# Reordering two engine queues around the end of a tile, and more zeroing matmuls on TensorE

**Profile.** One profiled execution on the slowest core, in us unless ns is written; L12 is line 12 of the kernel. 1 busy time (PEld: TensorE's weight loads), 2 busy tenths in 40 slices (PEclk: granted clock), 3 DMA queues, 4 the chain that ended last, 5 costly groups with the idle time before them and its releaser, 6 DMA issues.

```text
span 1200.7 us, 21458 instructions
## 1 busy us (share of the span) xinstructions
PE 1176.4 (98%) x7016; PEld 1027.6 (86%) x7016; DVE 911.1 (76%) x1859; ACT 679.3 (57%) x1466; POOL 579.5 (48%) x629
## 2 busy tenths in 40 slices
PE   6899999999999999999999999999999999999998
PEld 5788888888888888888888888888888888888886
DVE  8867877778877778777778777788777787777874
ACT  7655555654566555556555565555565555655553
POOL 2644455535444545455454545454554445553534
PEclk9999999999999999999999999999999999999999
DMA  5111110111101111101111001111011111011000
GB/s 195 36 44 54 44 54 18 44 52 48 48 20 51 44 52 44 52 17 52 44 52 44 33 37 44 52 44 52 17 52 44 52 44 45 25 44 52 26 35 36
DMA packets 29796, 55.39 MB, mean 46 GB/s; under 512 B 2384, under 2 KB 3024, under 8 KB 29776
## 3 DMA queue, kind: packets, MB, share of 16 engines
q1 hardware_dynamic: 28800, 54.53, 12.5%
q10 hardware_dynamic: 976, 0.60, 0.2%
HBM read 38.35 MB, written 16.78 MB: 46 GB/s over the span
## 4 chain that ended last, share of the span: by engine, by line
PE 72%; DVE 19%; issue 7%; ACT 1%; DVEq 0%; POOL 0%; POOLq 0%; ACTq 0%
PE f_ps L1222 43%; DVE mix L916 8%; PE y_ps L1222 8%; PE s_ps L1460 6%; PE a_ps L1222 4%; DVE act L916 3%; DVE g L1043 3%; PE x_ps L1399 2%; PE f_ps L1256 2%; PE b_ps L1429 2%; DVE xkT_lo L832 2%; DVE ypick L1005 1%; PE a_ps L1394 1%; PE b_ps L1366 1%; PE a_ps L1366 1%
## 5 line engine op out<-in xcount | busy, mean ns | idle before, releaser
L1005 DVE TENSOR_TENSOR ypick<-x_ps,pick 128x256 f32<-128x256 f32 x192 | 80.8, 421 | 210.9 <-PE x_ps L1399 210.8
L419 POOL TENSOR_TENSOR v_lo<-v,v_hi 128x512 fp32r<-128x512 f32 x64 | 82.6, 1291 | 200.7 <-ACT v_hi L528 200.7
L434 POOL TENSOR_TENSOR actT_lo<-act,actT_hi 128x512 fp32r<-128x512 f32 x64 | 92.1, 1440 | 171.5 <-ACT actT_hi L661 170.4
L528 ACT ACTIVATE turn<-a_ps 128x256 f32<-128x256 f32 x192 | 73.1, 381 | 173.7 <-PE a_ps L1394 173.7
L1222 PE MATMUL f_ps<-xkT_hi,wfk_lo 128*128 128x256 f32 x512 | 151.6, 296 | 0.0
L1222 PE MATMUL f_ps<-xkT_lo,wfk_hi 128*128 128x256 f32 x512 | 144.6, 283 | 0.0
L1222 PE MATMUL f_ps<-xkT_hi,wfk_hi 128*128 128x256 f32 x512 | 144.5, 282 | 0.0
L916 DVE SCALAR_TENSOR_TENSOR mix<-xt,rest_mu,mix 128x256 f32<-128x256 f32 x128 | 142.3, 1152 | 0.8 <-ACT mix L528 0.8
L440 POOL TENSOR_TENSOR o<-o,g 128x512 f32<-128x512 f32 x62 | 85.5, 1379 | 98.2 <-DVE o L1056 98.2
L1222 PE MATMUL f_ps<-wr_hi,xrT_lo 128*128 128x512 f32 x256 | 112.6, 440 | 0.0
L1222 PE MATMUL f_ps<-wv_hi,xnT_lo 128*128 128x512 f32 x256 | 108.2, 423 | 4.0 <-DVE g L1043 1.1
(11 more groups left out here) (206 smaller groups left out, 3454.8 us busy)
## 6 DMA issues: line engine op xcount, KB each, us to landing
x_in<-x SPq DMA_DIRECT2D x32, 512.0 KB, 3.3
x_res<-x SPq DMA_DIRECT2D x32, 512.0 KB, 4.1
out<-o SPq DMA_DIRECT2D x64, 256.0 KB, 2.0
stage<-Wv_t SPq DMA_DIRECT2D x2, 512.0 KB, 7.4
g<-Wfk_t SPq DMA_DIRECT2D x2, 512.0 KB, 10.8
x_res<-Wfv_t SPq DMA_DIRECT2D x2, 512.0 KB, 13.8
gate_r<-Wr_t SPq DMA_DIRECT2D x1, 512.0 KB, 11.7
o<-Wr_t SPq DMA_DIRECT2D x1, 512.0 KB, 12.6
```

The lines of the kernel that those rows point to most:

```text
L419: nc.gpsimd.tensor_tensor(v[t.par][1][:, j], v32, v[t.par][0][:, j].bitcast(F32), ALU.subtract).then_inc(v_lo, 1)
L434: nc.gpsimd.tensor_tensor(actT[1][:, half], act32[:, half], actT[0][:, half].bitcast(F32), ALU.subtract).then_inc(act_lo, 1)
L528: return nc.scalar.activation(out_, in_, ACT.Copy, **kw)
L1005: V.tensor_tensor(ypick, x_ps[:, 0:C].unsqueeze(1).to_broadcast([P, 2, C]), pick[:, i - 1], ALU.mult).then_inc(picked, 1)
```

**Timings so far.**

| what | value |
|---|---|
| time, median of 3 runs | 1202.28 us (1200.85 to 1202.99) |
| time of the profiled execution | 1202.5 us |
| span of the profiled execution | 1200.7 us |
| mean granted clock of TensorE | 0.998 |
| TensorE matmuls busy | 1176.4 us, 98% |
| VectorE busy | 911.1 us, 76% |
| ScalarE busy | 679.3 us, 57% |
| GpSimd busy | 579.5 us, 48% |

**Task.**

```python
xn = _layernorm(x, axis=-1)
s = _L0_attn_ref(xn, ...)            # the recurrence below, after a second layernorm
g = _silu(_L0_ffn_ref(xn, ...))
x = x + s * g

def step(W, qkv):                    # over all 4096 rows of each sequence
    q_t, k_t, v_t = qkv
    y_t = W @ q_t
    err = W @ k_t - v_t
    W = W - 0.01 * outer(err, k_t)
# _L0_attn_ref returns xn + y

xr = mu_r * x + (1.0 - mu_r) * x_prev
xk = mu_k * x + (1.0 - mu_k) * x_prev
r = sigmoid(xr @ W_r)
out = r * (square(relu(xk @ W_k)) @ W_v)
```

**Change tried.** ScalarE (`step` of the first part of the diff): the rounding of the second half of the gate mix, `gate_high(.., 1)`, and `silu_mix(.., 1)` move from the end of a step to the start of the next, behind `kq_copy`. `squared(t, 1)` moves ahead of `key_part(n)`, `turned_blocks(t, 4)` ahead of `s_high(p, 1)`, and `tanh_r(t, 0)` ahead of `xn_high(n)`. VectorE: `s_low(p, 1)` moves behind `pick_factors(t, 5)`; of the two chunks of `key_mix(n, 1)` one stays ahead of `pick_factors(t, 6)` and one comes behind it; `gated_mix(t, 1)` moves from behind both gate mixes to between them. TensorE: the two matmuls that write zeros to the state banks run seven times at the start, and twice more ahead of the first step.

```diff
--- before.py
+++ after.py
@@ -677,7 +677,9 @@
                 p, n = t + -1, t + 1
                 if main:
                     kq_copy(t)
-                if prev:
+                    gate_high(t, 1)
+                if prev:
+                    silu_mix(p, 1)
                     t_high(p)
                 if main:
                     kqT_copy(t, 0)
@@ -705,34 +707,29 @@
                 if main:
                     relu(t, 1)
                     turned_blocks(t, 3)
+                    squared(t, 1)
                 if nxt:
                     key_part(n)
+                if main:
+                    turned_blocks(t, 4)
                 if prev:
                     s_high(p, 1)
+                if main:
+                    tanh_r(t, 0)
                 if nxt:
                     xn_high(n)
-                if main:
-                    turned_blocks(t, 4)
-                    squared(t, 1)
-                if nxt:
                     key_high(n, 0)
                 if main:
-                    tanh_r(t, 0)
                     turned_blocks(t, 5)
-                if main:
                     tanh_r(t, 1)
                 if nxt:
                     key_high(n, 1)
-                if nxt:
                     gate_part(n)
                 if main:
                     turned_blocks(t, 6)
                     silu_mix(t, 0)
                 if nxt:
                     gate_high(n, 0)
-                    gate_high(n, 1)
-                if main:
-                    silu_mix(t, 1)
 
             def first_step(t):
                 n = t + 1
@@ -909,13 +906,14 @@
                 dve.wait_ge(xnT_hi, n.nth(1, 1))
                 rest(xnT[1], xt[:, :, 1:TT + 1], xnT[0]).then_inc(xnT_lo, 1)
 
-            def mixed(n, m, mu, part, own, made):
+            def mixed(n, m, mu, part, own, made, chunks=None):
 
                 dve.wait_ge(part, n.nth(1, 1))
-                for c in range(m * HC, (m + 1) * HC):
+                for c in chunks or range(m * HC, (m + 1) * HC):
                     last = V.scalar_tensor_tensor(own[:, c], xt[:, c, 0:TT], rest_mu[:, mu, c:c + 1], own[:, c],
                                                   ALU.mult, ALU.add)
-                last.then_inc(made, 1)
+                if c == (m + 1) * HC - 1:
+                    last.then_inc(made, 1)
 
             def low(n, m, own, dst, hi, lo):
 
@@ -923,12 +921,12 @@
                 dve.wait_ge(hi, n.nth(2, m + 1))
                 rest(dst[1][:, part], own[:, part], dst[0][:, part]).then_inc(lo, 1)
 
-            def key_mix(n, m):
+            def key_mix(n, m, chunks=None):
                 if m == 0:
                     dve.wait_ge(xt_first, n.nth(1, 1))
                     if isinstance(n.pair, int) and n.off < 1:
                         dve.wait_ge(rest_done, 1)
-                mixed(n, m, 1, xk_part, mix, xk_mix)
+                mixed(n, m, 1, xk_part, mix, xk_mix, chunks)
 
             def key_low(n, m):
                 low(n, m, mix, xkT, xk_hi, xk_lo)
@@ -1117,26 +1115,29 @@
                 if main:
                     pick_factors(t, 4)
                 if prev:
-                    s_low(p, 1)
                     y_added(p, 1)
                 if nxt:
                     key_mix(n, 0)
                 if main:
                     pick_factors(t, 5)
+                if prev:
+                    s_low(p, 1)
                 if nxt:
-                    key_mix(n, 1)
+                    key_mix(n, 1, (CC - 2,))
                 if main:
                     pick_factors(t, 6)
                 if nxt:
+                    key_mix(n, 1, (CC - 1,))
                     key_low(n, 0)
                 if main:
                     gated_mix(t, 0)
                 if nxt:
                     key_low(n, 1)
                     gate_mix(n, 0)
+                if main:
+                    gated_mix(t, 1)
+                if nxt:
                     gate_mix(n, 1)
-                if main:
-                    gated_mix(t, 1)
 
             first = Tile(0, 0)
             block_masks()
@@ -1628,13 +1629,18 @@
                 kv_half(t, 1, 0)
                 kv_half(t, 1, 1)
 
+            def zero_states(times):
+                for _ in range(times):
+                    for i in range(2):
+                        nc.tensor.matmul(s_ps[i], s_hi[i][:, 0:P], s_hi[i], start=True, stop=False,
+                                         skip_group_check=True)
+
             pe.wait_ge(dve_zero, 1)
-            for i in range(2):
-                nc.tensor.matmul(s_ps[i], s_hi[i][:, 0:P], s_hi[i], start=True, stop=False,
-                                 skip_group_check=True)
+            zero_states(7)
             for j in range(J):
                 xn_transposes(Tile(0, 0), j)
             bias_through_beta(0)
+            zero_states(2)
             first_step(Tile(0, 0))
             for t in range(1, FIRST):
                 step(Tile(0, t))
```

More of the change, by code:

```diff
@@ L1136, in step @@
                     gate_mix(n, 0)
-                    gate_mix(n, 1)
                 if main:
                     gated_mix(t, 1)
+                if nxt:
+                    gate_mix(n, 1)
             first = Tile(0, 0)
```

**Estimate beforehand.** The prediction took TensorE to set the time. From 1202.3 us it subtracted 4.7 for the steady steps and 1.0 for the start, giving 1196.6 us, range 1190 to 1206.

**Outcome.** Run time stayed within half a per cent, up by 0.35%.

The changed kernel takes 1205.99 us (1204.96 to 1206.31, 7 runs), the kernel before beside it 1202.27 us (7 runs): ratio 1.0035, 95% interval 1.0025 to 1.0045. It is slower by about 4 us. The kernel before varies by some 3 us from run to run (1199.46 to 1202.99 us over all its runs), so a difference of a single microsecond is read from many runs only.

What follows compares the result with a forecast made beforehand.

Steps and rivals of the forecast that it cites:

- What bounds the kernel: Whole kernel: TensorE sets the time, with one repeated gap at the value matmuls, 30 waits for VectorE's gated mix, 9.7 us.
- Closing the gap wins little by itself: Steady steps: values starting 0.3 us sooner only make TensorE wait at the inverse's transpose, unless VectorE's whole tail is earlier.
- moving this copy forward gives nothing by itself: ScalarE's copy of kq: keeping it foremost guards the earlier schedule and by itself gives nothing.
- VectorE wins a little, 0.15 us in each of 31 steps: VectorE's tail in steady steps: about half of the 0.32 us idle is won, 4.7 us in all.
- The rival: Split chunks: each waits out a GpSimd operation that begins just before the first; 1213 us, chance of slower 0.20.
- The term of 0.4 us a step: In the slower case, the last pick comes about 0.4 us later in each step, 31 x 0.4 = 12 us more.
- The start: First microseconds on TensorE: zeroing fills idle time at no cost and TensorE leaves it faster, estimated gain 1 us.

**Why the prediction was wrong.**

**What bounds the kernel: right.** TensorE was named as the engine that sets the time, with one repeated gap of 0.3 us at the value matmuls. Its matmuls are busy 98% of the span, and the gap closed as forecast: the 30 waits for the gated mix are not in the new profile.

**Closing the gap wins little by itself: right.** The prediction said that TensorE would only meet the next late result, the pick that ends the inverse. With the gated mix alone put between the gate mixes the kernel took 1200.74 us beside 1200.78. The wait was then found at ScalarE's copy of kq (31 waits, 19.4 us), a place that the prediction had passed over: it said that moving this copy forward gives nothing by itself. That holds here only because the pick bounds as well: in the step looked at it ended 0.06 us before TensorE's transposition.

**"VectorE wins a little, 0.15 us in each of 31 steps": this step failed.** The tail of VectorE grew by 0.29 us instead, from 8.00 to 8.29 us between the fifth doubling product and the pick that ends the inverse, and a step from 36.58 to 36.78 us. The argument weighed two durations: GpSimd's subtraction for the activations leaves the stretch, and VectorE's moved state subtraction adds its own time. The first did leave, from 598.50 us, beside the mix chunks, to 596.01 us, ahead of them, but what GpSimd does there in sum is not what counts. What counts is how many VectorE instructions with two SBUF inputs come due while a GpSimd instruction is running, since each of them then lasts until that one ends and its own work is done: 1.78 us for a subtraction that takes 0.68 us alone. Nor did the moved state subtraction count by its own 0.6 us: putting it back gave 0.2 us a step. It cost by pushing the next chunk behind the start of a GpSimd instruction. The measured 1205.99 us lies at the upper edge of the stated range, 1190 to 1206, and on the side opposite to the forecast of 1196.6.

**The main cause of the slower time** is the new place of VectorE's state subtraction, behind the fifth pick. It is enough to explain the loss: with it put back ahead of that pick, and nothing else changed, the kernel took 1199.74 us beside 1200.78 before, 0.49% less than the changed kernel, and the steady step fell from 36.78 us to 36.57, where it was before (36.58). Behind the pick it delays the first chunk by 0.6 us, past the start of GpSimd's 2.2 us subtraction; the chunk takes 2.33 us instead of 0.47, runs between two GpSimd instructions, holds up the second by 0.2 us, and everything behind that is 0.2 us later in every step. The split of the key mix into two chunks is the second cost: it puts one more instruction behind the sixth pick, where it has to wait its turn. With both undone the kernel took 1189.81 us beside 1201.11, 0.93% faster. With the split alone undone it took 1210.61 us, so the split softened the late subtraction (21 us without the split, 6 us with it) and cost 9 to 10 us of its own where the subtraction was early. That GpSimd's turns are the mechanism is shown by the run in which only a GpSimd addition was cut to one column: 1190.66 us, with VectorE's low part of the keys back from 1.78 to 0.68 us.

**What the rest of the change won** is some 11 us, and only in part shown. The added zeroing alone gave 1.4 us, the gated mix alone, put between the gate mixes, nothing. That leaves about 10 us for ScalarE's new order, alone or with the gated mix, and no run times it alone. The likely reason is argued from the traces and not tested: with GpSimd's subtraction for the activations out of the way, both mix chunks finish in 0.87 us ahead of GpSimd's next subtraction, where they took 3.67 us before.

The Trainium skill, page "SBUF — State Buffer", section "SBUF: two separate sides", tells of the port pair that VectorE and GpSimd share: "whichever [...] starts first gets the pair for the whole instruction; the other fully blocks", for VectorE instructions with two SBUF inputs among others. The traces agree: started 0.43 us ahead of GpSimd, a chunk takes 0.47 us; started 0.16 us behind, 2.33 us; and the gated mix, one of whose two tensor inputs lies in PSUM, takes 0.68 us with GpSimd in the middle of an addition (before, at 604.04 us), and 0.67 to 0.69 us in all its 64 places.

**The rival, right in the collision and too large in size.** The prediction gave 1213 us for the case that GpSimd's subtraction begins just before the first split chunk. That is what happened, by 0.16 us. Its reason, that ScalarE rounds the input of that subtraction later, was half of it: GpSimd does wait for ScalarE there, but with the state subtraction put back the chunk started 0.43 us ahead of GpSimd, at the same rounding. The term of 0.4 us a step was 0.2 us (36.78 - 36.58), so 5.9 us and not 12. The profile before could not settle which of the two would start first, so it deserved more than a chance of 0.2.

**The start: about right.** The prediction put 1 us on it, because added zeroing fills idle time and TensorE leaves it faster. With the zeroing alone the kernel took 1199.4 us beside 1200.78, interval 0.2 to 2.5 us, which holds the 1 us. The eight transposes at the start take 1.09 us, not 1.97, and the first product behind them starts 0.8 us sooner. The first inverse, at 59.2 us in the changed kernel and 61.2 before, says more than that, but a kernel with no added zeroing had it at 59.0 us in its trace, so that part is a difference between executions.

**What to carry to other kernels.**

Before an instruction of VectorE is moved, note which GpSimd instructions run around its new place and whether both its inputs are in SBUF. If so, ask which starts first: a start 0.2 us later can cost a whole GpSimd instruction, and a chunk that gets in just ahead costs GpSimd a fraction of that. When a wait is closed, look for the next result that the waiting engine needs within a few microseconds, since the gain ends there. And edits that each look neutral should be timed apart and together: here the place of one subtraction and the split of one mix cost about 15 us together (ratio 1.0035 with them, 0.9907 without) and hid what the others won, and the split helped or hurt by the place of the subtraction.

**What the runs showed of the hardware.**

That the small side of a collision also costs was new to me. A VectorE chunk of about 0.4 us that slips between two GpSimd instructions makes the second last 1.49 us and not 1.29, and that 0.2 us went through GpSimd, VectorE and TensorE into the kernel's time.

TensorE runs at two rates in the start although the granted clock is given as 1.00. Timeline and stretches of the kernel before (in the second, the granted clock is the figure 1.00 behind the busy times), then the timeline of the same matmuls in the kernel with only the gated mix moved, whose start is the same program:

```profile
14.66 0.41 PE L1222 MATMUL f_ps<-xnT_hi,wkq_hi 128*128 128x256 f32 x1
14.87 0.41 PE L1222 MATMUL f_ps<-xnT_lo,wkq_hi 128*128 128x256 f32 x1
```

```profile
9.00:17.00 8.00, 6.40 (x28) 6.11 (x29) 6.98 (x17) 5.80 (x9) 2.91 (x4) 1.00 0.93 352
```

```profile
14.50 0.28 PE L1223 MATMUL f_ps<-xnT_hi,wkq_hi 128*128 128x256 f32 x1
14.61 0.28 PE L1223 MATMUL f_ps<-xnT_lo,wkq_hi 128*128 128x256 f32 x1
```

The matmuls of 256 columns start 0.21 us apart in the first and 0.12 us apart in the second, as they do behind the zeroing matmuls (13.79 and 13.91 us). 256 columns in 0.21 us are 1.2 GHz; in 0.12 us they are 2.1 GHz, so the level is that of 2.4 GHz. The Trainium skill, page "TensorE: Matmul & The Clock Gate", section "Wait — 56ns, not 53.3ns?", gives the distance of starts as N ÷ 1.2 GHz when cold and N ÷ 2.4 GHz + about 2.5 ns when warm, an estimate of 213 and 109 ns for these; the traces, at 0.21 and 0.12 us, agree on which level is which. In both traces without added zeroing TensorE had been idle for 4.86 us in front of the eight transposes, which then took 1.97 us. One was at the upper level by 14.5 us, the other still at the lower at 16.8 us and at the upper by 17.8 (products of 512 columns start 0.23 us apart from there), so the moment of the rise differs between executions of the same start. Where TensorE had been busy with zeroing for 6.18 us instead, the transposes took 1.09 us. So in the first microseconds of this kernel the distance of starts tells the level, and the printed clock does not.
